# Column gathers in the first layer of a relational graph kernel: 8 and 24 steps a tile become 6 and 16

**Trace summary.** How to read it: one execution, slowest core, us unless ns; L and a number is a source line. 1 busy time by engine, 2 the same in 40 slices (tenths; PEclk the granted TensorE clock), 3 DMA queues, 4 the chain that set the end, 5 groups by cost and what they waited for, 6 DMA issues and landing times. The chain is left out here.

```text
span 3001.0 us, 92645 instructions
## 1 busy us (share of the span) xinstructions
PE 2000.6 (67%) x12798; PEld 1812.3 (60%) x12798; DVE 1571.1 (52%) x12509; ACT 1827.2 (61%) x14142; POOL 2196.2 (73%) x2318
## 2 busy tenths in 40 slices
PE   7887877777777566656566556666666666666656
PEld 5577766666666455555566556545655555555556
DVE  6555555555444345555555555535555555555554
ACT  2266666666554266666666666626766666666653
POOL 6777777777777577777777777757777777777773
PEclk7588899999888787778777777778777777778878
DMA  3111111111111311111111111131111111111132
GB/s 107 52 55 55 56 56 56 55 56 56 55 56 54 87 55 56 55 56 55 56 56 55 56 55 56 55 88 56 56 56 55 56 55 56 55 55 55 55 98 67
DMA packets 113862, 178.74 MB, mean 60 GB/s; under 512 B 43242, under 2 KB 73336, under 8 KB 113256
## 3 DMA queue, kind: packets, MB, share of 16 engines
q0 software_dynamic: 73696, 151.08, 17.7%
q1 hardware_dynamic: 39252, 21.65, 2.6%
q10 hardware_dynamic: 308, 0.08, 0.0%
HBM read 163.03 MB, written 9.60 MB: 58 GB/s over the span
## 5 line engine op out<-in xcount | busy, mean ns | idle before, releaser
L503 POOL DMA_INDIRECT ring<-node_table,src_t x1516 | 1435.7, 947 | 509.7 <-issue 337.4
L1014 ACT COPY act_cols<-h_t 128x1 f32 x13056 | 1322.8, 188 | 556.6 <-issue 550.4
L1315 PE MATMUL ps_a<-onehot,ring 128*128 128x128 f32 x4992 | 862.3, 326 | 916.3 <-DMA ring<-node_table,src_t 534.8
L1315 PEld LDWEIGHTS ps_a<-onehot,ring 128*128 128x128 f32 x4992 | 741.0, 228 | 1004.8 <-DMA ring<-node_table,src_t 552.5
L725 DVE TENSOR_SCALAR onehot<-iota,key,weight 128x128 f32<-128x128 f32 x2496 | 850.1, 357 | 481.6 <-DVEq L312 480.2
L503 POOL DMA_INDIRECT ring<-in_x,src_t x787 | 757.4, 962 | 251.6 <-issue 182.1
L1331 PE MATMUL ps_o<-sums,w_rel 128*128 128x128 f32 x4944 | 851.9, 346 | 2.2 <-PEq L312 2.2
L752 DVE COPY dve_cols<-h_t 128x1 f32 x6656 | 488.7, 146 | 688.7 <-issue 650.4
L1331 PEld LDWEIGHTS ps_o<-sums,w_rel 128*128 128x128 f32 x4944 | 833.4, 263 | 3.0 <-issue 2.8
L1043 ACT COPY sums<-ps_a 128x512 f32<-128x512 f32 x624 | 360.8, 578 | 302.1 <-ACTq L312 298.9
L737 DVE TENSOR_TENSOR out_t<-out_t,ps_o 128x16 f32 x2496 | 430.0, 172 | 29.4 <-DVEq L312 27.9
(11 more groups left out here) (157 smaller groups left out, 622.0 us busy)
## 6 DMA issues: line engine op xcount, KB each, us to landing
ring<-node_table SPq DMA_DIRECT2D x3328, 0.5 KB
ring<-in_x SPq DMA_DIRECT2D x1664, 0.5 KB
ring<-node_table,src_t POOLq DMA_INDIRECT x1516
ring<-in_x,src_t POOLq DMA_INDIRECT x787
node_table<-ring SPq DMA_DIRECT2D x24, 256.0 KB
out_rows<-ring SPq DMA_DIRECT2D x12, 256.0 KB
act_row_idx<-in_src ACTq DMA_DIRECT2D x102, 0.5 KB
w_rel<-in_L_gnn_Ws SPq DMA_DIRECT2D x3, 512.0 KB
```

What stands on the lines that cost most here:

```text
L503: nc.gpsimd.indirect_dma_start(out=ring[:, q % G, t, :], out_offset=None, in_=source, in_offset=bass.IndirectOffsetOnAxis(ap=src_t[:, q * ...
L1014: ins = nc.scalar.copy(act_cols[:, b, e:e + 1], sources[e % reads])
L1315: ins = nc.tensor.matmul(ps_a[b][:, t * KEYS:(t + 1) * KEYS], ring[:, q % G, t, :], onehot[:, b, t, :], start=True, stop=True)
```

**Timings so far.**

| what | us |
|---|---|
| median of 3 runs | 3014.95 |
| lowest and highest | 3002.83, 3015.79 |
| profiled execution, its time | 3002.83 |
| profiled execution, its span | 3001.0 |
| GpSimd busy | 2196.2 (73%) |
| TensorE busy | 2000.6 (67%) |
| ScalarE busy | 1827.2 (61%) |
| VectorE busy | 1571.1 (52%) |

**Computes.**

```python
def _rgcn_layer(x, src, dst, edge_type, W, W_root, b):
    out = x @ W_root + b
    x_src = x[src]
    for r in range(R):                       # R = 8
        mask = (edge_type == r).astype(x.dtype)
        agg = segment_sum(x_src * mask[:, None], dst, num_segments=n)
        cnt = segment_sum(mask, dst, num_segments=n)
        out = out + (agg / jnp.maximum(cnt, 1.0)[:, None]) @ W[r]
    return out
# h = relu(layer) twice, then a third layer; out = layernorm(x + h)
```

**Patch.** One line: a tile of the first layer is spread over 6 steps instead of 8 on ScalarE, and over 16 instead of 24 on VectorE. `column_tiles` fits as many tiles into the 208 steps as it can, so their number grows, and GpSimd gathers what nobody else owns.

```diff
-COLUMNS = {"act": (GT - 2, (8, 5)), "dve": (GT - 3, (24, 9))}
+COLUMNS = {"act": (GT - 2, (6, 5)), "dve": (GT - 3, (16, 9))}
```

**Outcome.** New time over old: 1.0142, so slower.

The kernel takes 3055.05 us (median; 3014.11 before in the same comparison), a ratio of 1.0142 with a 95% interval of 1.0118 to 1.0167: 41 us slower, where 15 were forecast.

The account below looks back on a forecast made before the run. The prediction took the first layer's summing loop, slowed by ScalarE's copies from 3.95 to 4.34 us a step, to set that layer's end: 23 us later, less some 8, plus 15 us; 3030 us, range 3000 to 3066.

Parts of the forecast that it names:

- Thirteen gathers fewer give 17 us, if the loop keeps up: GpSimd in the first layer: 13 gathers fewer at 1.28 us each take 17 us from the gathering.
- The loop, not GpSimd, would set the end: First layer: the summing loop at 4.34 us a step, not the gathers, ends it at about 1044 us.
- ScalarE's waits would absorb half of the price: ScalarE, 300 to 700 us: waits of 59.0 and 0.9 us take up new copies, some 0.2 us a step left.
- The price of the copies: ScalarE's columns, 300 to 700 us: a third more of 159.9 us busy and 76.8 us idle, 79 us.
- 4.34 us a step and 23 us: First layer's loop: 198 steps at 4.34 us and ten at 4 us end it 23 us later.
- 8 us off in case the waits shrank further: First layer's end: some 8 us less than 23 us later if the waits shrink further.
- VectorE's half more columns: VectorE in the first layer: half as many columns again, one reason why some 0.2 us of ScalarE's waits stay.

**Why the forecast of slower was right and its size too small.**

**The main cause.** The kernel became 41 us slower (3055.05 against 3014.11 us, ratio 1.0142, interval 1.0118 to 1.0167) because ScalarE's copies of single columns rose from 16 to 21.4 in each step of the first layer, and ScalarE stands in the loop that sets this layer's pace. The step grew from 3.95 to 4.47 us between 300 and 700 us, and ScalarE's busy time in a step by 0.53 us, from 2.60 to 3.13. With ScalarE's tiles alone packed closer, the kernel took 3045.69 us and a step 4.46; with VectorE's alone, 3013.06 us, no change. With every new tile kept but the copies in a step put back to their old number, the step was 3.99 us and the kernel took 2999.37 us (3013.39 us before the change, beside these three). The measured time lies inside the forecast's range of 3000 to 3066 us, but the slowdown is nearly three times the 15 us of its sum.

**Thirteen gathers fewer give 17 us, if the loop keeps up: right, within 3 us.** When the loop did keep up, with TensorE's look-up and turn of the edge-count tile put ahead of the weights, the second layer's gathers began 15.8 us earlier than before; with the copies put back to their old number they began 14.2 us earlier (at 1023.1 us). The kernel took 0.9951 and 0.9955 of the time before. In the change as made nothing of it arrives: GpSimd ends 14.8 us earlier and then waits 80.2 us in one piece, 24.6 before.

**The loop, not GpSimd, would set the end: right.** It had run at its own pace until about 750 us, with a lead of gathered tiles, and only then waited for gathers. The change lengthened the stretch that was not bound by them until it filled the layer: from 750 to 1000 us a step takes 4.50 us, and TensorE, which waited 66.7 us for gathered rows there before the change, has no such wait left.

**ScalarE's waits would absorb half of the price: wrong, and this is the step that failed.** The forecast took 0.58 us of ScalarE's wait in each step for slack that its new copies would fill down to 0.2 us. The wait stayed at 0.56 us. It stands before the cast, and the cast takes a tile that TensorE turns only after it has applied the weights, sixteen matmul instructions in every second step. TensorE in turn can't do its next look-up before that cast. Two runs show it. With half of the weight products left out the wait fell to 0.22 us a step and the step to 4.09. With the look-up and the turn put ahead of the weights, all the work of the change kept, the wait fell from 49.9 to 0.5 us in 400, the step to 3.89 us, and the kernel took 2992.74 us, faster than the one before (3007.48 us beside it). Moving the cast behind the column copies, on ScalarE, did not help: the wait moved to the sums (0.7 to 40.0 us), the step took 4.59 us and the kernel 3066.76 us.

**The granted clock had no term in the forecast, and has a part in this.** TensorE's mean granted clock from 300 to 700 us fell from 0.92 to 0.86 with the change, a mean between the two levels of 1.2 and 2.4 GHz. A group of 16 weight products takes about 2.0 us at the higher level and 3.3 us at the lower. Before the change 19 groups of 50 were long, after it 26 of 44. The mean wait of the cast fell behind the short ones from 0.62 to 0.17 us and behind the long ones from 2.09 to 1.80 us, so the copies did fill some of it, and the long groups made up for that. With the old share of long groups the wait after the change would have been some 0.4 us a step instead of 0.56, by an estimate from these means. So about 0.17 of the 0.52 us may have come by way of the clock; no run holds the clock and changes the copies. It is not a cause beside the copies: with their old number put back it was 0.92 again. Nor does it set the pace by itself: with half of the weight products left out it was 0.78 and the step 4.09 us, and with the look-up and the turn put ahead of the weights, 20 of 52 groups were long, but the cast waited only 0.5 us in all, and a step took 3.89 us at 0.88, less than the 3.95 us at 0.92 of the kernel before.

**The price of the copies: too high, which hid part of the first miss.** The forecast raised the copies' busy time and the idle time before them by a third each, 0.78 us a step. Only ScalarE's busy time grew, by 0.53 us; the idle time at the copies stayed, 0.76 and 0.77 us a step. The copies overlap: each lasts 188 ns in the trace, but 16 of them in a row take 1.58 us, 0.1 us each, and 5.4 more a step at 0.1 us are about the 0.53 us. The Trainium skill ("Perfetto Trace Analysis", section "Optimizing Scalar/DVE Operations") gives ScalarE about 93 ns of overhead for an instruction on SBUF and says that the profiled latency is about twice this; the trace agrees with its 0.1 us and 188 ns.

Together the forecast had 4.34 us a step and 23 us, and then took 8 us off in case the waits shrank further, which left 15. With the measured 0.13 us more over 198 steps, 26 us, and without the 8, its sum would have been 49 us, against 41 measured. The rest lies at the ends of the layer, where steps were shorter than 4.47 us: 4.38 us from 150 to 300 us and 3.81 us from 1000 to 1050 us. The two errors had opposite signs, 0.24 us too much for the copies and 0.37 us too much taken off for the wait, so the forecast came nearer than its parts.

**VectorE's half more columns: rightly kept small.** Alone, VectorE's columns lengthened the step to 4.12 us, within what the gathers hide, and halved VectorE's own wait before the cell tile, from 50.6 to 23.0 us in 400. Why more of that wait was filled than of ScalarE's has not been tried.

The Trainium skill ("Perfetto Trace Analysis", section "Optimization Strategy") advises to find the gaps of an engine within the stretch in question, to see which semaphore and which instruction end them, and to make that dependence start sooner. The runs here agree: doing so with the turned tile was worth some 57 us (the changed kernel took 1.0142 of the time before the change, with the look-up and the turn put ahead 0.9951).

Left open: how much of the step the clock would give back if it stayed, and whether the turn ahead of the weights would speed up the old number of columns too. There gathers set the end from 750 us on, so little is to be expected, but it was not tried.

**What to carry to other kernels.**

Before a wait is booked as slack for new work on an engine, follow what ends it: a wait on a chain that comes back to the same engine a step later may be part of the loop's period. On ScalarE 0.53 us of new work lengthened the step by 0.52 us; VectorE's wait in the same loop was half filled, so such a wait needs a trial. Ask too what the longer step does to the granted clock of the engine that is waited for. Look then for what needlessly stands in that chain, here a long matmul group ahead of a short turn. And where the feeder of a pipeline starts with a lead, read the pace of the consumer from the stretch in which it doesn't wait for the feeder; that pace, not the feeder's, says how much work may be moved onto the consumer's side.

**What the runs showed of the hardware beyond expectation.**

Single-column copies on ScalarE, 188 ns each, follow each other at 0.1 us. Sixteen weight products on TensorE, a 128x128 f32 form, took 1.95 us where the granted clock was 1.00 and 3.30 us where it was 0.58, in the same kernel 9 us apart. The granted clock from 300 to 700 us was 0.92, 0.86 and 0.78 before, after, and with half of the weights left out, and one such product lasted 318, 346 and 373 ns on average. TensorE was busy 314, 302 and 296 of 400 us there, so its busy time hides how much less it did: it contains the longer products.
